# Narrow attention: both halves of a step's products with the values in front of the transposes

## The chip, the cores and the metric

The kernel runs on one core of one Trainium2 chip. The metric is device time in microseconds (us) of one execution, the median of three timed runs; lower is better. The engines are named as in the profile: PE (TensorE, matrix products and transposes), PEld (its weight loads), DVE (VectorE), ACT (ScalarE), POOL (GpSimd) and SP (SyncE, which issues the transfers).

## What is computed

Four blocks follow one another on x (8 batches, 256 tokens, 256 features): a gated cross attention with MLP (L0), an expert layer with self attention, cross attention and a two-way MLP (L1), a memory attention with a gate (L2), and the first block again with other weights (L3). The change touches the cross attention of L1 alone: 16 heads of width 8 over a context of 1601 rows.

```python
ci = rms_norm(hidden_states, ln_post_cross_w)
cq = heads(ci @ cq_w, NH, CHD)                 # 16 heads, width 8
ckv = encoder_outputs @ ckv_w                  # context: 8 x 1601 x 128
ck, cv = jnp.split(ckv, 2, axis=-1)
ck, cv = (heads(ck, NH, CHD), heads(cv, NH, CHD))
cctx = sdpa(cq, ck, cv, causal=False)          # softmax(q k^T / sqrt(8)) v
cctx = cctx.transpose(0, 2, 1, 3).reshape(b, l, CC)
hidden_states = hidden_states + cctx @ cdense_w
```

## The kernel before

The program is a row of phases; one of them, `narrow_attention_phase` (name `L1_cross`), is the subject. It works through 8 batches `b`, in each through 4 groups `j` of 4 heads, and in each group through 8 steps `s`: step `s` is one head `s % 4` for one half (128 rows) `s // 4` of the queries. That is 8 x 4 x 8 = 256 steps. Batches 1 to 6 are one hardware loop (`drive`, L1254), batch 0 and batch 7 are written out ahead of it and behind it. Each engine runs its own list of instructions in the order in which it is written, and the lists are tied by semaphores alone.

One step runs through three engines, and several steps are under way at once:

- PE makes the scores of step t in four banks `ps_s` (`scores`, L1363: 4 products of 402 columns), once DVE has read those of step t-1 (semaphore `maxed`).
- DVE takes the row maximum and adds the bias, from `ps_s` into `probs` (`rowmax`, L1514). ACT turns `probs` into exponentials in place (L1638).
- PE transposes the probabilities of step t-2 (`turn`, L1358), 128 columns at a time: 13 transposes in four pieces g = 0, 1, 2, 3 of 4, 4, 4 and 1. There are two banks for them, `ps_t[g % 2]`: pieces 0 and 2 go to one, 1 and 3 to the other. ACT copies pieces 0 and 1 to `pT` (`take`, L1614), DVE pieces 2 and 3 (L1520). `fills.wait_free` lets PE write a piece only when the piece before it in the same bank has been copied: piece 2 waits for ACT's copy of piece 0, piece 3 for ACT's copy of piece 1, and pieces 0 and 1 for DVE's copies of pieces 2 and 3 of the step before.
- PE multiplies the transposed probabilities of an earlier unit (4 heads, one half of the queries) with the values (`pv`, L1374). A unit has 13 tiles of the context, spread over four steps as parts of 4, 3, 3 and 3 tiles; each part is cut into a first and a second half: 2 and 2, or 1 and 2 tiles. A tile is 4 products of 32 columns of weights, one per head, which stand in 4 rows of the trace each as 2 records, 8 records a tile. The `pT` of units with even `s // 4` lie in the tiles `A` and `Bw`.

PE's list of one step is, in this order: scores; first half of `pv`; in some steps a product that makes the next batch's queries or keys (`make_q`, `make_k`, in the last group of a batch) or values (`make_v`, L1352, in steps 5, 6 and 7 of the first group; it also uses `ps_t`); `turn` 0 and 1; second half of `pv`; in steps 2 and 6 the `output` product (L1393), in step 4 the `spread_inverse` products (L1387; in step 0 they stand ahead of `turn` 0); `turn` 2 and 3. In the very first group of batch 0, steps 2 to 5 have no `pv`, so there `turn` 0 to 3 follow each other directly.

In the names of the rows the layer's number is left out: `L_cross_ps_t` is `ps_t` of this phase. `ident` is the unit matrix of the transposes.

Of the kernel before, what the change touches and what calls it, by code (L numbers as in the profile page):

```python
# [1139 lines left out]
def narrow_attention_phase(nc, st, io, name, heads, width):  # L1140
# [45 lines left out]
    with Phase(nc, name) as ph:  # L1186
# [145 lines left out]
        def _(pe):  # L1332
# [3 lines left out]
            def make_q(b):  # L1336
                for f in range(2):
                    ins = pe.matmul(ps_m[:, 0:Q], wq[:, f, :], st.XT[:, f, bass.ts(b, Q)], start=(f == 0), stop=(f == 1))
                ins.then_inc(q_made, 1)

            def make_k(i):
                c, w = EVEN_CHUNKS[i]
                pe.matmul(ps_m[:, 0:w], wk[:, :], ctx[:, c:c + w], start=True, stop=True).then_inc(k_made, 1)
# [7 lines left out]
            def make_v(g):  # L1351
                fill(g, lambda k, out: pe.matmul(out, ctx[:, k * P:min(k * P + P, S)], wv[:, :], start=True, stop=True))  # L1352

            def turn(b, g, r, kind):

                source = probs[(r - 2) % HG]
                fills.wait_free(pe, taken, b, (g, r), kind)
                fill(g, lambda k, out: pe.transpose(out, source[:, k * P:min(k * P + P, S)], st.ident[:, :]))  # L1358

            def scores(t, s, par):  # L1360
                qt, i = s // HG, s % HG
                for bank, (c, w) in enumerate(EVEN_CHUNKS):
                    ins = pe.matmul(ps_s[:, bank * BANK:bank * BANK + w], q_head[par][i][:, qt * P:(qt + 1) * P], k_mixed[par][:, c:c + w],  # L1363
                                    start=True, stop=True)
                ins.then_inc(scored, 1)

            def pv(j, qt, part, half):

                tiles = PV_TILES[part]
                for k in (tiles[:len(tiles) // 2], tiles[len(tiles) // 2:])[half]:  # L1370
                    w = min(P, S - k * P)
                    for i in range(HG):
                        c = (HG * j + i) * width
                        ins = pe.matmul(ps_u[i * PAD:(i + 1) * PAD, 0:P], v_sb[0:w, k, c:c + PAD],  # L1374
                                        pT[qt][i][0:w, k, :], start=(k == 0), stop=(k == KT - 1))
                if (part, half) == (len(PV_TILES) - 1, 1):
                    ins.then_inc(pv_done, 1)

            def wait_turned(b, r, part, kind):

                fills.wait_taken(pe, taken, b, (part, r), kind)

            def spread_inverse(m, qt):

                pe.wait_ge(inverted, m + 1)
                for i in range(HG):
                    ins = pe.matmul(ps_m[i * PAD:(i + 1) * PAD, Q:Q + P], inv[:, qt, i:i + 1].to_broadcast([P, PAD]),  # L1387
                                    st.ident[:, :], start=True, stop=True)
                ins.then_inc(inv_spread, 1)

            def output(m, j):
                pe.wait_ge(u_ready, m + 1)
                pe.matmul(ps_m[:, 0:D], u_sb[:, :], wo[:, j, :], start=True, stop=True).then_inc(out_made, 1)  # L1393

            def group(b, j, first, last):
                J, par = NJ * b + j, j % 2
                before = (j - 1) % NJ
                at_start = isinstance(b, int) and b == 0
                kind = "first" if at_start else "middle"
                making = j == NJ - 1 and not last  # L1400
                for s in range(TILES):
                    t, r = TILES * J + s, TILES * j + s
                    if s == 0:
                        pe.wait_ge(q_picked, HG * (J + 1))
                        pe.wait_ge(k_spread[par], 64 * (NJ // 2 * b + j // 2 + 1))
                    if not (first and s == 0):
                        pe.wait_ge(maxed, t)
                    scores(t, s, par)

                    if s < 2:  # L1410
                        part, unit = s + 2, (before, 0)
                        turned_in = (b, TILES * j - 3) if j else (b - 1, TILES * NJ - 3)
                    elif s < 6:
                        part, unit, turned_in = s - 2, (before, 1), (b, TILES * j + 1)
                    else:
                        part, unit, turned_in = s - 6, (j, 0), (b, TILES * j + 5)
                    if s in (2, 6) and not first:
                        pe.wait_ge(u_ready, 2 * J + s // 4 - 1)
                    if not first or s >= 6:
                        back_kind = "first" if isinstance(b, int) and b == 1 and turned_in[1] > r else kind  # L1420
                        wait_turned(*turned_in, part, back_kind)
                        pv(*unit, part, 0)

                    if s == 0:
                        if not (at_start and j < 2):
                            pe.wait_ge(x_added, 2 * J - 2)
                        if not first:
                            spread_inverse(2 * J - 2, 0)
                        if making:
                            make_q(b + 1)  # L1430
                    if 1 <= s < 5 and making:
                        if s == 1:
                            pe.wait_ge(q_ready, b + 2)
                            pe.wait_ge(ctx_loaded, 16 * (b + 2))
                        elif s == 3:
                            pe.wait_ge(x_added, 2 * J - 1)
                        else:
                            pe.wait_ge(k_ready, 4 * (b + 1) + s - 1)
                        make_k(s - 1)
                    if j == 0:  # L1440
                        for g in V_FILLS.get(s, ()):
                            fills.wait_free(pe, taken, b, ("V", g), kind)
                            make_v(g)
                    if not first or s >= 2:
                        pe.wait_ge(exped, t - 1)
                        turn(b, 0, r, kind)
                        turn(b, 1, r, kind)
                    if not first or s >= 6:
                        pv(*unit, part, 1)
                    if s == 2 and not first:  # L1450
                        if making:
                            pe.wait_ge(k_ready, 4 * (b + 1) + 2)
                        else:
                            pe.wait_ge(inv_taken, 2 * J - 1)
                        output(2 * J - 2, before)
                    if s == 4 and not first:
                        if making:
                            pe.wait_ge(k_ready, 4 * (b + 1) + 4)
                        else:
                            pe.wait_ge(x_added, 2 * J - 1)  # L1460
                        spread_inverse(2 * J - 1, 1)
                    if s == 6 and not first:
                        pe.wait_ge(inv_taken, 2 * J)
                        output(2 * J - 1, before)
                    if not first or s >= 2:
                        turn(b, 2, r, kind)
                        turn(b, 3, r, kind)
# [28 lines left out]
            for i in range(4):  # L1496
                if i == 0:
                    pe.wait_ge(q_ready, 1)
                else:
                    pe.wait_ge(k_ready, i)  # L1500
                make_k(i)
            drive(pe, group, finish)

        @block.vector
# [1155 lines left out]
```

## Time and profile before

| | before |
|---|---|
| three runs, us | 5981.07, 5995.4, 6029.56 |
| median, us | 5995.4 |
| span of the profiled execution, us | 5983.1 |
| narrow attention in it, us from the span's start | 2432 to 3493, of this 1061 |
| PE busy over the whole span | 5528.3 us, 92% |
| DVE, ACT busy over the whole span | 51%, 50% |

The profiled execution is at the fast end of the three runs. Times in rows are counted from its first instruction. A matrix product's end is modelled and products overlap in the pipeline, so the time from the start of one row to the start of the next tells more than the row's length.

### The profile page before, as it was taken

Reading aid. Unit: us, or ns where it says so; the run is one execution under the profiler, and the core shown is the slowest. Engines: PE = TensorE matmul, PEld = TensorE weight load, DVE = VectorE, ACT = ScalarE, POOL = GpSimd, SP = SyncE. Lnnn points to the kernel's source line nnn. Section 1 sums busy time; section 2 is a strip of 40 time slices with the busy share of each in tenths; the row PEclk is TensorE's granted clock in tenths of the full one; section 3 lists DMA queues with packets and bytes.
Section 4 is the critical chain, followed back from the end, with each engine's and each line's share of the span. In section 5 each row is a group of like instructions: output and inputs, shape, how many; then the busy total and the mean of one; then the engine's idle time right before and its main releaser. Section 6 shows DMA issues by size and latency. Waiting matters only on the chain. (4 is left out here: it accounts for less than half of the span.)

```text
span 5983.1 us, 115762 instructions
## 1 busy us (share of the span) xinstructions
PE 5528.3 (92%) x43160; PEld 4534.1 (76%) x43160; DVE 3035.7 (51%) x5324; ACT 2979.0 (50%) x5599; POOL 818.6 (14%) x1090
## 2 busy tenths in 40 slices
PE   7999999999998798799999969868999999999997
PEld 6888888888886576577777759547888888888886
DVE  3444444444444334577677756343444444444444
ACT  4554554554553455576666730234554454454552
POOL 1111111101101132111011132001101111111101
PEclk9999999999998899899999989988999999999998
DMA  1000000000000000121111100110000000000000
GB/s 50 8 1 8 8 1 8 8 1 8 1 1 15 24 0 0 43 46 33 33 45 33 34 30 0 69 38 26 8 1 8 8 1 8 8 1 8 1 1 28
DMA packets 32466, 98.18 MB, mean 16 GB/s; under 512 B 8320, under 2 KB 19840, under 8 KB 30848
## 3 DMA queue, kind: packets, MB, share of 16 engines
q1 hardware_dynamic: 32000, 91.43, 5.4%
q8 instruction: 358, 5.87, 0.4%
q14 instruction: 108, 0.88, 0.0%
HBM read 58.77 MB, written 2.10 MB: 10 GB/s over the span
## 5 line engine op out<-in xcount | busy, mean ns | idle before, releaser
L975 DVE CUSTOM_DVE_ANT_0 L_attn_probs<-L_attn_ps_s,L_attn_bias 128x1608 f32<-128x1608 f32 x512 | 938.5, 1833 | 942.7 <-PE L_attn_ps_t L838 933.5
L1075 ACT ACTIVATE L_attn_pT<-L_attn_ps_t 128x512 f32<-128x512 f32 (+1 forms) x1536 | 746.2, 486 | 1239.3 <-PE L_attn_ps_t L838 1239.3
L838 PE MATMUL L_attn_ps_t<-ident,L_attn_probs 128*128 128x128 f32 (+1 forms) x6656 | 1009.4, 277 | 18.2 <-DVE L_attn_pT L982 7.2
L838 PEld LDWEIGHTS L_attn_ps_t<-ident,L_attn_probs 128*128 128x128 f32 (+1 forms) x6656 | 752.0, 140 | 217.6 <-issue 136.2
L1098 ACT ACTIVATE L_attn_probs<-L_attn_probs,L_attn_negmax 128x1601 f32<-128x1601 f32 x512 | 832.0, 1625 | 2.6 <-DVE L_attn_negmax L975 2.6
L862 PE MATMUL L_attn_ps_u<-L_attn_pT,L_attn_v_sb 128*64 128x256 f32 (+1 forms) x6656 | 830.5, 387 | 0.0
L862 PEld LDWEIGHTS L_attn_ps_u<-L_attn_pT,L_attn_v_sb 128*64 128x64 f32 (+1 forms) x6656 | 433.1, 136 | 243.9 <-issue 45.5
L821 PE MATMUL L_attn_ps_s<-L_attn_ctx_hi,L_attn_g_hi 128*128 128x402 f32 x2048 | 509.8, 371 | 38.5 <-issue 31.5
L1514 DVE CUSTOM_DVE_ANT_0 L_cross_probs<-L_cross_ps_s,L_cross_bias 128x1608 f32<-128x1608 f32 x256 | 467.1, 1825 | 69.6 <-PE L_cross_ps_s L1363 49.3
L1358 PE MATMUL L_cross_ps_t<-ident,L_cross_probs 128*128 128x128 f32 (+1 forms) x3328 | 480.3, 283 | 22.4 <-DVE L_cross_v_sb L1520 19.4
L821 PE MATMUL L_attn_ps_s<-L_attn_ctx_lo,L_attn_g_hi 128*128 128x402 f32 x2048 | 468.2, 350 | 0.0
L821 PE MATMUL L_attn_ps_s<-L_attn_ctx_hi,L_attn_g_lo 128*128 128x402 f32 x2048 | 466.2, 349 | 0.0
L1358 PEld LDWEIGHTS L_cross_ps_t<-ident,L_cross_probs 128*128 128x128 f32 (+1 forms) x3328 | 368.2, 142 | 124.1 <-issue 76.5
L1638 ACT ACTIVATE L_cross_probs<-L_cross_probs,L_cross_negmax 128x1601 f32<-128x1601 f32 x256 | 418.5, 1635 | 26.8 <-DVE L_cross_negmax L1514 26.6
L982 DVE COPY L_attn_pT<-L_attn_ps_t 128x512 f32<-128x512 f32 x512 | 349.9, 683 | 120.4 <-PE L_attn_ps_t L838 120.4
L992 DVE TENSOR_TENSOR L_attn_g_lo<-L_attn_ps_m,L_attn_g_hi 128x256 fp32r<-128x256 f32 x256 | 108.8, 425 | 583.1 <-ACT L_attn_g_hi L1089 583.1
L821 PEld LDWEIGHTS L_attn_ps_s<-L_attn_ctx_hi,L_attn_g_lo 128*128 128x128 f32 x2048 | 386.5, 192 | 0.1
L821 PEld LDWEIGHTS L_attn_ps_s<-L_attn_ctx_lo,L_attn_g_hi 128*128 128x128 f32 x2048 | 384.8, 191 | 0.5
L1083 ACT ACTIVATE L_attn_v_sb<-L_attn_ps_t 128x512 f32<-128x512 f32 (+1 forms) x256 | 139.0, 543 | 494.1 <-PE L_attn_ps_t L852 494.1
L821 PEld LDWEIGHTS L_attn_ps_s<-L_attn_ctx_hi,L_attn_g_hi 128*128 128x128 f32 x2048 | 348.0, 192 | 42.6 <-issue 35.3
L777 POOL CAST L_attn_a_hi<-A 128x256 fp32r<-128x256 f32 x256 | 102.1, 399 | 1914.3 <-PE L_attn_ps_m L829 1913.3
L1363 PE MATMUL L_cross_ps_s<-L_cross_k_mixed,L_cross_q_head 128*128 128x402 f32 x1024 | 258.9, 375 | 37.6 <-issue 20.9
(276 smaller groups left out, 9133.2 us busy)
## 6 DMA issues: line engine op xcount, KB each, us to landing
L_attn_ctx_in<-in_ctxT SPq DMA_DIRECT2D x16, 804.0 KB, 4.5
L_cross_k_mixed<-L_cross_k_hi SPq DMA_DIRECT2D x64, 201.0 KB, 3.5
L_cross_k_mixed<-L_cross_k_lo SPq DMA_DIRECT2D x64, 201.0 KB, 4.3
memory_ctx<-in_ctx SPq DMA_DIRECT2D x8, 832.0 KB, 5.9
L_cross_ctx<-in_ctxT SPq DMA_DIRECT2D x8, 804.0 KB, 5.9
memory_ctxT<-in_ctxT SPq DMA_DIRECT2D x8, 804.0 KB, 4.3
A<-in_L_mlp_w SPq DMA_DIRECT2D x4, 1024.0 KB, 6.0
L_attn_mask_in<-in_mask SPq DMA_DIRECT2D x16, 200.5 KB, 4.4
```

Source lines behind the costliest of these rows:

```text
L821: ins = pe.matmul(ps_s[:, bank * BANK:bank * BANK + w], g, c_part[:, c:c + w], start=start, stop=stop)
L838: ins = pe.transpose(ps_t[g % 2][0:w, (k % 4) * P:(k % 4 + 1) * P], source[:, k * P:k * P + w], st.ident[:, :])
L862: ins = pe.matmul(ps_u[i * width:(i + 1) * width, 0:Q], v[0:w, k, head:head + width], pT[j % 2][i][0:w, k, :], start=(k == 0), stop=(k == ...
L975: dve.tensor_tensor_reduce(out=by_chunk(probs[qt]), in0=by_bank(ps_s), in1=by_chunk(bias), scale=-1.0, scalar=BIG, op0=ALU.add, op1=ALU.mi ...
L982: dve.tensor_copy(pT[j % 2][s // 2][:, 4:8, s % 2 * P:(s % 2 + 1) * P], ps_t[1][:, :].rearrange("p (k q) -> p k q", q=P)).then_inc(taken[1 ...
L1075: act.activation(pT[j % 2][s // 2][0:w, tiles[0]:tiles[-1] + 1, s % 2 * P:(s % 2 + 1) * P], ps_t[g % 2][0:w, 0:P * len(tiles)].rearrange(" ...
L1083: act.activation(v_sb[j // 2 % 2][0:w, 2 * part:2 * part + tiles, :], ps_t[0][0:w, 0:2 * P * tiles].rearrange("p (k c) -> p k c", c=2 * P) ...
L1098: act.activation(probs[qt][:, 0:S], probs[qt][:, 0:S], ACT.Exp, scale=-1.0, bias=negmax[:, qt:qt + 1], accum_out=rowsum[:, par, i, qt:qt + ...
L1358: fill(g, lambda k, out: pe.transpose(out, source[:, k * P:min(k * P + P, S)], st.ident[:, :]))
L1363: ins = pe.matmul(ps_s[:, bank * BANK:bank * BANK + w], q_head[par][i][:, qt * P:(qt + 1) * P], k_mixed[par][:, c:c + w], start=True, stop ...
L1514: dve.tensor_tensor_reduce(out=by_chunk(probs[i]), in0=by_bank(ps_s), in1=by_chunk(bias), scale=-SCALE, scalar=BIG, op0=ALU.add, op1=ALU.m ...
L1638: act.activation(probs[i][:, 0:S], probs[i][:, 0:S], ACT.Exp, scale=-1.0, bias=negmax[:, i:i + 1], accum_out=rowsum[:, qt, i:i + 1]).then_ ...
```

## The change

In every step that has `pv`, the second half of the part moves from behind `turn` 1 to a place right behind the first half, ahead of `make_q`, `make_k`, `make_v`, `turn` 0 and `turn` 1. No instruction is added or removed, no semaphore, buffer or size is changed, and the lists of the other engines are the same.

```diff
                         wait_turned(*turned_in, part, back_kind)
-                        pv(*unit, part, 0)
+                        for half in range(2):
+                            pv(*unit, part, half)
...
                         turn(b, 0, r, kind)
                         turn(b, 1, r, kind)
-                    if not first or s >= 6:
-                        pv(*unit, part, 1)
                     if s == 2 and not first:
```

PE's list at a plain step (step 3 of a later group, a part of 3 tiles) before: scores, the 4 products of the first half, pieces 0 and 1, the 8 products of the second half, pieces 2 and 3, the next scores.

```order
L1363 MATMUL L_cross_ps_s<-L_cross_k_mixed,L_cross_q_head 128x402 x4
L1374 MATMUL L_cross_ps_u<-L_cross_pT,L_cross_v_sb 32x128 x4
L1358 MATMUL L_cross_ps_t<-ident,L_cross_probs 128x128 x8
L1374 MATMUL L_cross_ps_u<-L_cross_pT,L_cross_v_sb 32x128 x8
L631 REGISTER_ALU
L1358 MATMUL L_cross_ps_t<-ident,L_cross_probs 128x128 x4
L1358 MATMUL L_cross_ps_t<-ident,L_cross_probs 65x128
```

The same step of PE's list in the changed kernel: the 12 products stand together, and nothing but a register operation is left between pieces 0, 1 and pieces 2, 3.

```order
L1363 MATMUL L_cross_ps_s<-L_cross_k_mixed,L_cross_q_head 128x402 x4
L1374 MATMUL L_cross_ps_u<-L_cross_pT,L_cross_v_sb 32x128 x12
L1358 MATMUL L_cross_ps_t<-ident,L_cross_probs 128x128 x8
L631 REGISTER_ALU
L1358 MATMUL L_cross_ps_t<-ident,L_cross_probs 128x128 x4
L1358 MATMUL L_cross_ps_t<-ident,L_cross_probs 65x128
```

PE's list at an output step (step 2 of a group, a part of 4 tiles) before, where the `output` product stands behind the second half.

```order
L1363 MATMUL L_cross_ps_s<-L_cross_k_mixed,L_cross_q_head 128x402 x4
L1374 MATMUL L_cross_ps_u<-L_cross_pT,L_cross_v_sb 32x128 x8
L1358 MATMUL L_cross_ps_t<-ident,L_cross_probs 128x128 x8
L1374 MATMUL L_cross_ps_u<-L_cross_pT,L_cross_v_sb 32x128 x8
L1393 MATMUL L_cross_ps_m<-L_cross_wo,L_cross_u_sb 128x256
L631 REGISTER_ALU
L1358 MATMUL L_cross_ps_t<-ident,L_cross_probs 128x128 x4
L1358 MATMUL L_cross_ps_t<-ident,L_cross_probs 65x128
```

The same output step in the changed kernel: the `output` product stays, and is now what stands between the two pairs of pieces.

```order
L1363 MATMUL L_cross_ps_s<-L_cross_k_mixed,L_cross_q_head 128x402 x4
L1374 MATMUL L_cross_ps_u<-L_cross_pT,L_cross_v_sb 32x128 x16
L1358 MATMUL L_cross_ps_t<-ident,L_cross_probs 128x128 x8
L1393 MATMUL L_cross_ps_m<-L_cross_wo,L_cross_u_sb 128x256
L631 REGISTER_ALU
L1358 MATMUL L_cross_ps_t<-ident,L_cross_probs 128x128 x4
L1358 MATMUL L_cross_ps_t<-ident,L_cross_probs 65x128
```

## Rows read from the trace of the kernel before

**Rows 1.** Busy time by stretch (us); the phase, a half-clock stretch, a stretch with waits

```profile
2432.00:3493.00 1061.00, 1004.51 (x11940) 761.54 (x11940) 763.92 (x1281) 742.54 (x1139) 112.29 (x124) 0.97 0.15 34
...
2823.30:2829.60 6.30, 5.37 (x44) 3.90 (x44) 1.84 (x2) 1.53 (x4) 3.63 (x4) 0.50 0.02 5
...
2849.00:2856.00 7.00, 5.88 (x78) 4.52 (x77) 3.62 (x6) 3.52 (x7) 0.00 (x0) 1.00 0.00 0
```

**Rows 2.** Timeline of PE, a plain step behind the end of a spread step

```profile
2907.64 0.64 PE L1374 MATMUL L_cross_ps_u<-L_cross_pT,L_cross_v_sb 128*32 128x128 f32 x16
2908.10 0.40 PE L1387 MATMUL L_cross_ps_m<-ident,L_cross_inv 128*32 128x128 f32 x8
2908.43 0.76 PE L1358 MATMUL L_cross_ps_t<-ident,L_cross_probs 128*128 128x128 f32 x5
2908.95 0.99 PE L1363 MATMUL L_cross_ps_s<-L_cross_k_mixed,L_cross_q_head 128*128 128x402 f32 x4
2909.87 0.43 PE L1374 MATMUL L_cross_ps_u<-L_cross_pT,L_cross_v_sb 128*32 128x128 f32 x8
2910.22 1.09 PE L1358 MATMUL L_cross_ps_t<-ident,L_cross_probs 128*128 128x128 f32 x8
2911.25 0.65 PE L1374 MATMUL L_cross_ps_u<-L_cross_pT,L_cross_v_sb 128*32 128x128 f32 x16
2911.82 0.77 PE L1358 MATMUL L_cross_ps_t<-ident,L_cross_probs 128*128 128x128 f32 x5
2912.35 0.98 PE L1363 MATMUL L_cross_ps_s<-L_cross_k_mixed,L_cross_q_head 128*128 128x402 f32 x4
```

**Rows 3.** Timeline of ACT and DVE, the same plain step

```profile
2910.92 1.08 ACT L1614 ACTIVATE Bw<-L_cross_ps_t 128x512 f32<-128x512 f32 x2 [0.64 <-PE L_cross_ps_t L1358]
...
2910.13 1.83 DVE L1514 CUSTOM_DVE_ANT_0 L_cross_probs<-L_cross_ps_s,L_cross_bias 128x1608 f32<-128x1608 f32 x1
...
2912.52 0.88 DVE L1520 COPY Bw<-L_cross_ps_t 128x512 f32<-128x512 f32 x2 [0.19 <-PE L_cross_ps_t L1358]
```

**Rows 4.** Tile view of ps_t: shortest, median, longest ns, first and last start

```profile
L1358 PE MATMUL L_cross_ps_t<-ident,L_cross_probs x3328: 271/273/477, 2441.1 to 3486.1; 128*128 128x128 f32 x181, 128*65 128x128 f32 x15
L1614 ACT ACTIVATE L_cross_pT<-L_cross_ps_t x256: 588/597/606, 2459.4 to 3485.4; 128x512 f32<-128x512 f32 x128
```

**Rows 5.** Timeline of PE and ACT, the first group, pieces 0 to 3 with nothing between

```profile
2444.84 1.07 PE L1358 MATMUL L_cross_ps_t<-ident,L_cross_probs 128*128 128x128 f32 x8
2446.16 0.81 PE L1358 MATMUL L_cross_ps_t<-ident,L_cross_probs 128*128 128x128 f32 x5 [0.25 <-ACT A L1614]
...
2445.51 1.09 ACT L1614 ACTIVATE A<-L_cross_ps_t 128x512 f32<-128x512 f32 x2 [0.25 <-PE L_cross_ps_t L1358]
```

**Rows 6.** Timeline of PE, the end of an output step

```profile
2900.96 0.70 PE L1393 MATMUL L_cross_ps_m<-L_cross_wo,L_cross_u_sb 128*128 128x256 f32 x2
2901.50 0.71 PE L1358 MATMUL L_cross_ps_t<-ident,L_cross_probs 128*128 128x128 f32 x5
2901.96 0.80 PE L1363 MATMUL L_cross_ps_s<-L_cross_k_mixed,L_cross_q_head 128*128 128x402 f32 x3
```

**Rows 7.** Timeline of PE, ACT and DVE, steps that also make values

```profile
2848.76 0.66 PE L1358 MATMUL L_cross_ps_t<-ident,L_cross_probs 128*128 128x128 f32 x4 [0.24 <-ACT L_cross_v_sb L1614]
...
2851.93 1.16 PE L1352 MATMUL L_cross_ps_t<-L_cross_wv,L_cross_ctx 128*128 128x128 f32 x8
2854.21 1.06 PE L1358 MATMUL L_cross_ps_t<-ident,L_cross_probs 128*128 128x128 f32 x8 [1.12 <-DVE L_cross_v_sb L1520]
...
2860.24 0.66 PE L1358 MATMUL L_cross_ps_t<-ident,L_cross_probs 128*128 128x128 f32 x4 [1.33 <-DVE L_cross_v_sb L1520]
...
2848.11 0.60 ACT L1614 ACTIVATE L_cross_v_sb<-L_cross_ps_t 128x512 f32<-128x512 f32 x1 [0.29 <-PE L_cross_ps_t L1352]
...
2853.37 0.69 DVE L1520 COPY L_cross_v_sb<-L_cross_ps_t 128x512 f32<-128x512 f32 x1
```

**Rows 8.** Timeline of PE, a step at half clock

```profile
2826.94 1.97 PE L1358 MATMUL L_cross_ps_t<-ident,L_cross_probs 128*128 128x128 f32 x8
```

## Prediction

> **What bounds the kernel now.** I read the busy times by stretch first. Narrow attention is 1061 us of the span, and in it PE is busy 1004.5 us, DVE 763.9 and ACT 742.5 [rows 1]. So PE's list sets the time of this phase, and a change pays or costs what it does to the length of that list, waits included. The rest of the program, some 4,900 us, is not touched.
>
> Then the timeline of one plain step, a step with nothing in it but scores, `pv` and transposes. From the start of its scores at 2908.95 to the next scores at 2912.35 it lasts 3.40 us, and the starts of PE's rows cut it in five: scores 0.92, first half of `pv` (8 records) 0.35, pieces 0 and 1 (8 transposes) 1.03, second half (16 records) 0.57, pieces 2 and 3 (5 transposes) 0.53 [rows 2]. No row there has an idle remark: PE never waits.
>
> ACT and DVE in the same step: ACT starts its two copies at 2910.92 after 0.64 us of waiting for PE's transposes. DVE runs its row maximum from 2910.13 to 2911.96 and waits 0.19 us for piece 2 [rows 3]. Both follow PE, with time in hand.
>
> The important thing is a wait that is now covered. Piece 2 goes into the bank of piece 0, so it needs ACT's copy of piece 0. That copy starts 0.70 behind the first transpose (2910.22 to 2910.92) and takes 0.60 [rows 2 to 4], so the bank is free at 1.30. Piece 2 starts at 1.60 (2911.82) [rows 2]: the second half of `pv` fills exactly the time in which ACT empties the bank.
>
> **The change, step by step.** It removes nothing and moves the second half by three or more rows on PE's queue. It carries no transfer and passes no other queue.
>
> *What it saves.* A change between transposes (128 columns of weights) and `pv` (32 columns) costs PE time. Eight transposes last 1.09 and five 0.77, so one is worth 0.107, and the last of eight starts 1.09 - 0.27 = 0.82 behind the first, with 0.27 the median of one [rows 2, 4]. A ninth would start at 0.93, but the first product of `pv` starts at 1.03. On the way back, five transposes behind `output` last 0.71 [rows 6], behind `pv` 0.77 [rows 2]: another 0.06. And 8 further records cost 0.57 - 0.35 = 0.22 inside a run, while the half that stands alone costs 0.57 for its 16. So the 24 records in one run take 0.57 + 0.22 = 0.79, and a plain step without any wait would be 0.92 + 0.79 + 0.93 + 0.46 (pieces 2 and 3 without a restart, 2901.50 to 2901.96 [rows 6]) = 3.10, or 0.30 less.
>
> The Trainium skill, "TensorEngine Tiling (Array Packing)", section "Tiling Modes" under "Key Properties", says why: changing the tiling mode drains TensorE, changing the tile alone does not. The trace agrees: 128-column scores follow a transpose 0.03 behind its start (0.53 - 0.50), `pv` follows one 0.21 behind. By that rule alone the step would gain the 0.30.
>
> *What it costs.* The cover of ACT's copy goes. Piece 2 now stands right behind piece 1, at 0.93, and waits until 0.70 + 0.60, plus the time in which PE sees the copy's end. A step that makes values has that time: ACT's copy ends at 2848.11 + 0.60 = 2848.71 and the waiting transpose starts at 2848.76 [rows 7], 0.05. So 1.35. The trace of before even holds the new order once: in the first group, pieces 0 and 1 start at 2444.84 and pieces 2, 3 at 2446.16, held by ACT's copy, 1.32 later [rows 5]. I take 1.34, a stall of 0.41. Queued behind the waiting transpose are pieces 2, 3 and the next scores. Piece 3 waits for ACT's second copy, which ends at 0.70 + 1.08 = 1.78 [rows 3], seen at 1.83; piece 3 is due at 1.34 + 0.50 = 1.84, so it adds nothing.
>
> The new plain step: 0.92 + 0.79 + 1.34 + 0.53 = 3.58 against 3.40, **0.18 longer**. The others follow: DVE's row maximum ends at 2911.96, 3.01 behind its scores' start [rows 2, 3], and the next scores are due at 3.58, so DVE does not become the limit; ACT waits longer than before.
>
> Plain steps are s = 0, 1, 3, 5, 7 of 3 later groups in 8 batches (120) and s = 0, 1, 3 of the first group in 7 batches (21), 141 in all. Five of them (s = 0 behind the loop's jump back) run at half clock [rows 1, 8]; there 8 transposes take 1.97, ACT's copy is hidden behind piece 1, and the saved changes remain: I take -0.2 each. So 136 x 0.18 = +24.5 and 5 x -0.2 = -1.
>
> *Output steps* (s = 2, 6; 48 + 7 = 55). `output` stays between pieces 1 and 2 and covers the copy. Before: 0.92 + 0.57 + 1.03 + 0.57 + 0.54 + 0.46 = 4.09 [rows 2, 6]. After: 0.92 + 32 records 1.01 + transposes up to `output` + 0.54 + 0.46. No row shows a 128-column `output` behind a transpose; bounds are 0.85 (as scores follow) and 1.03 (as `pv` follows), and I take 0.93, as a further transpose would. Sum 3.86: -0.23, between -0.31 and -0.13. Piece 2 starts at 0.93 + 0.54 = 1.47, later than 1.34. 55 x -0.23 = -12.7.
>
> *Spread steps* (s = 4; 24 + 7 = 31). The spread products (0.33, 2908.10 to 2908.43 [rows 2]) put piece 2 at 1.03 + 0.33 = 1.36: no stall, and what is left is 0.92 + 0.79 + 1.36 + 0.52 = 3.59 against 0.92 + 0.35 + 1.03 + 0.46 + 0.33 + 0.52 = 3.61: -0.02, together -0.6.
>
> *Steps that make values* (s = 5, 6, 7 of the first group). In steps 6 and 7 PE already idles 1.12 and 1.33 waiting for DVE's copy of values [rows 7], and the second half now lies in that idle time. Step 7: piece 3 stood 0.59 (1.03 less four transposes) + 0.57 + 0.50 = 1.66 behind piece 1, and is now bound by ACT's copy at 1.34: -0.32, 8 times, -2.5. Step 6: 0.57 and the change of 0.10 go, but the values are ready 0.44 later, 2851.93 + 1.16 + 0.44 = 2853.53, while DVE was ready at 2853.37 [rows 7], so some 0.2 comes back: -0.47, 7 times, -3.3. Step 5: -0.32 by the same copy, +0.44 for the half put in front: +0.12, 7 times, +0.8.
>
> Sum: 24.5 - 1 - 12.7 - 0.6 - 2.5 - 3.3 + 0.8 = **+5.2 us**. The profiled execution would go from a span of 5983.1 to some 5988. It lies at the fast end of the three runs, whose median is 5995.4, so I forecast a median of **6000.5**. About 1%, 60 us, is what a measurement of this kernel can tell from no change.
>
> **The rivals.**
>
> *Faster: the stall doesn't come.* If ACT's copy freed the bank by 0.93, the 136 plain steps would gain 0.30 each instead of losing 0.18, 65 us more: 5995.4 + 5.2 - 65 = 5936. For it speak the 0.30 that the removed changes save and ACT's 0.64 of idle time. Against it: the copy waits for the transposes themselves, not for an idle ACT, and takes its 0.60; rows 5 show the stall [rows 5].
>
> *Slower: the clock.* PE would now idle some 0.4 us in over half of the steps. If the granted clock fell to its half level (1.2 GHz) for that, transposes would take 1.97 in place of 1.09 [rows 8], 1.8 times; a step of 3.10 without the stall becomes some 5.6, 2.2 more. Some 27 such steps make 1%; half of all 250 steps would give 6270. Against it: the stretch from 2849 to 2856, 5.88 us busy of 7 with a hole of 1.12, keeps a granted clock of 1.00 [rows 1, 7]. The clock fell only in the loop's jump, a far longer silence of PE. The Trainium skill, "TensorE: Matmul & The Clock Gate", section "A second HAM failure mode: psum-queue depth-cycling", describes just such short idling between groups of products as a cause of an oscillating clock; this trace speaks against it at this size of hole.
>
> *Slower: the release costs more.* Behind DVE's copy, which ends at 2853.37 + 0.69 = 2854.06, PE starts at 2854.21 [rows 7], 0.15 later and not 0.05. With 0.15 the plain steps cost 0.28: +14 us, 6014, still within 1%. It decides only from a release of 0.45 on.
>
> **How the numbers follow.** Forecast 0.91, no stall 0.03, clock 0.03, a slow release 0.03. Within 1% are the forecast and most of the slow release: 0.94; faster 0.03, slower 0.03. The bounds on the sum are -0.08 and +0.10 on 55 output steps (-4.4, +5.5) and -0.05 and +0.10 of release on 136 steps (-7, +14): from 5989 to 6020. Three runs of one kernel spread by 14 us below and 34 above their median, and a median of three new ones moves by a part of that: the range is 5972 to 6034.
>
> **What would show it.** Right: in a plain step the rows of PE read scores, 24 records, 8 transposes, then 5 transposes with an idle remark of about 0.25 to ACT's copy, 1.34 behind the eight; 3.58 from scores to scores; output steps of about 3.86; DVE and ACT rows as long as before; the phase's stretch at 0.97 of the clock, as now. Wrong: pieces 2 and 3 at 0.93 (no stall), a clock of 0.50 outside the loop's jumps, or PE waiting for DVE's row maximum ahead of scores.

## The result, and the profile after

The changed kernel takes 6015.84 us against 5983.76 us for the kernel before (medians of 20 runs each), a ratio of 1.0049 with a 95% interval of 1.0032 to 1.0067: slower by some 19 to 40 us, which is within 1%. The forecast was 6000.5 us against a median of 5995.4, that is +5 us. The profiled execution has a span of 6007.9 us, 24.8 more than before. The sign is the one forecast, and the change stays within 1% as forecast; the size is not.

From the first scores of the phase to the last, 1044.94 us became 1072.55: **+27.6 us**, where the sum gave +5.2. I use this distance below, since the rest of the program, which is not touched, differs by up to 16 us between profiled executions (4933.6 to 4949.6 in the nine that there are).

The stretch of the phase in the changed kernel (columns: stretch, its length, busy us and instructions of PE, PEld, DVE, ACT and POOL, granted clock, transfer share, GB/s) answers the first line of [rows 1]:

```profile
2427.00:3515.60 1088.60, 992.42 (x11940) 769.12 (x11940) 760.85 (x1280) 728.50 (x1139) 112.29 (x124) 0.97 0.15 33
```

It is 27.6 us longer, with PE busy 12 us less: PE does its products faster and stands still more. The granted clock is 0.97 as before.

A plain step and the start of the next one, from PE's timeline (start us, length us, engine, line, operation, tiles, count, and in brackets idle time and what ended it), answers [rows 2]:

```profile
2880.41 0.86 PE L1374 MATMUL L_cross_ps_u<-L_cross_pT,L_cross_v_sb 128*32 128x128 f32 x24
2881.20 1.09 PE L1358 MATMUL L_cross_ps_t<-ident,L_cross_probs 128*128 128x128 f32 x8
2882.54 0.81 PE L1358 MATMUL L_cross_ps_t<-ident,L_cross_probs 128*128 128x128 f32 x5 [0.25 <-ACT A L1613]
2883.12 1.00 PE L1363 MATMUL L_cross_ps_s<-L_cross_k_mixed,L_cross_q_head 128*128 128x402 f32 x4
2884.05 0.86 PE L1374 MATMUL L_cross_ps_u<-L_cross_pT,L_cross_v_sb 128*32 128x128 f32 x24
```

The four parts of the new step can be read off: scores 0.93 (2883.12 to 2884.05), 24 products 0.79 (2880.41 to 2881.20), pieces 0 and 1 with the stall 1.34 (2881.20 to 2882.54), pieces 2 and 3 0.58 (2882.54 to 2883.12). Together 3.64, and the idle remark names ACT's copy.

ACT and DVE in the same step, answering [rows 3]:

```profile
2880.82 1.80 DVE L1513 CUSTOM_DVE_ANT_0 L_cross_probs<-L_cross_ps_s,L_cross_bias 128x1608 f32<-128x1608 f32 x1
2881.89 1.08 ACT L1613 ACTIVATE A<-L_cross_ps_t 128x512 f32<-128x512 f32 x2 [0.94 <-PE L_cross_ps_t L1358]
```

ACT's copies start 0.69 behind the first transpose and take 1.08 for the pair, as before; ACT only waits longer for them. DVE's row maximum ends at 2882.62, well ahead of the next scores. Neither engine's own work became the bound.

The tile view of ps_t, answering the second line of [rows 4] (shortest, median and longest ns, first and last start):

```profile
L1613 ACT ACTIVATE L_cross_pT<-L_cross_ps_t x256: 592/597/606, 2455.2 to 3508.2; 128x512 f32<-128x512 f32 x128
```

An output step, answering [rows 6]; scores to scores 2875.63 to 2879.48:

```profile
2875.63 0.99 PE L1363 MATMUL L_cross_ps_s<-L_cross_k_mixed,L_cross_q_head 128*128 128x402 f32 x4
...
2877.56 1.09 PE L1358 MATMUL L_cross_ps_t<-ident,L_cross_probs 128*128 128x128 f32 x8
2878.49 0.60 PE L1393 MATMUL L_cross_ps_m<-L_cross_wo,L_cross_u_sb 128*128 128x256 f32 x2
2878.93 0.79 PE L1358 MATMUL L_cross_ps_t<-ident,L_cross_probs 128*128 128x128 f32 x5
2879.48 0.45 PE L1363 MATMUL L_cross_ps_s<-L_cross_k_mixed,L_cross_q_head 128*128 128x402 f32 x1
```

It lasts 3.85, where 3.86 was worked out, and `output` follows the first transpose by 0.93, as taken. Inside, two terms missed and cancel: piece 2 stands 0.44 behind `output` (0.54 in the sum), and the next scores stand 0.55 behind piece 2 (0.46). There is no idle remark ahead of piece 2, 1.37 behind piece 0: `output` covers the first copy. From piece 0 to the next scores it is 1.92 here (2877.56 to 2879.48), and 1.92 in the plain step above (2881.20 to 2883.12); the reason follows with the experiments.

Steps that make values, answering [rows 7]: the waits for DVE's copy of values were 1.12 and 1.33, and are 0.88 and 0.82.

```profile
2861.20 1.06 PE L1358 MATMUL L_cross_ps_t<-ident,L_cross_probs 128*128 128x128 f32 x8 [0.88 <-DVE L_cross_v_sb L1519]
...
2866.49 1.09 PE L1358 MATMUL L_cross_ps_t<-ident,L_cross_probs 128*128 128x128 f32 x8 [0.82 <-DVE L_cross_v_sb L1519]
2867.83 0.32 PE L1358 MATMUL L_cross_ps_t<-ident,L_cross_probs 128*65 128x128 f32 x1 [0.25 <-ACT L_cross_pT L1613]
```

At half clock, behind the loop's jump, the 13 transposes stand in one row without a wait; ACT's copy is faster than piece 1 there, as in the forecast (with [rows 8]):

```profile
2833.64 3.13 PE L1358 MATMUL L_cross_ps_t<-ident,L_cross_probs 128*128 128x128 f32 x13
```

To see where the 27.6 us come from I took the start of the scores of all 256 steps from both traces, and the change of each step's length:

| steps | number | change each, us | sum, us | forecast, us |
|---|---|---|---|---|
| plain | 104 | +0.24 | +25.1 | +18.7 |
| plain, the last of a group inside the loop, or the loop's entry and exit | 14 | +0.46 | +6.4 | +2.5 |
| plain, the last of a batch, up to the loop's jump back | 5 | +1.23 | +6.1 | +0.9 |
| behind the jump (s = 0, 1) | 10 | -0.12 | -1.2 | -0.1 |
| plain, making keys (s = 3) | 7 | +0.06 | +0.4 | +1.3 |
| output, not making keys | 48 | -0.24 | -11.3 | -11.0 |
| output, making keys (s = 2 of the last group) | 7 | +0.28 | +1.9 | -1.6 |
| spread, not making keys | 24 | +0.03 | +0.6 | -0.5 |
| spread, making keys | 7 | +0.31 | +2.2 | -0.1 |
| making values (s = 5, 6, 7 of the first group) | 23 | -0.15 | -3.4 | -5.0 |
| the rest (the first six steps) | 6 | +0.11 | +0.7 | 0 |

The last column is the forecast's value for each kind (+0.18 for plain and so on) times the number. Three places hold the miss: the plain step is 0.06 longer than worked out, the ends of groups and of the loop cost more, and the steps that make keys got longer where I had them shorter.

### The profile page after: what moved, and what is told of

It reads as the page before. It is cut to its first block and busy times, and to the rows that moved or that the text cites. A ratio compares the mean times of both kernels' runs of the same rounds, so it can differ in the third digit from the quotient of the medians.

```text
span 6007.9 us, 115762 instructions
## 1 busy us (share of the span) xinstructions
PE 5514.6 (92%) x43160; PEld 4540.4 (76%) x43160; DVE 3031.6 (50%) x5324; ACT 2965.1 (49%) x5599; POOL 818.6 (14%) x1090
```

## The experiments

All are compared with the kernel before, run beside them on the same chip (median 5985.96 us for the first four, 5985.45 us for the other three). The edits of the first two are shown against the kernel before, those of the others against the changed kernel.

### One tile left behind pieces 0 and 1

```diff
-                for k in (tiles[:len(tiles) // 2], tiles[len(tiles) // 2:])[half]:
+                for k in (tiles[:len(tiles) - 1], tiles[len(tiles) - 1:])[half]:
```

The order of calls is that of the kernel before; only the cut differs, so that 2 (or 3) tiles go in front and one stays.

> Of a step's part only one tile stays behind pieces 0 and 1, the others stand in front (2 and 1 tiles, or 3 and 1, in place of 1 and 2, or 2 and 2). Theory (the loss is ACT's copy of piece 0 without cover, and PE's list losing its lead at the wait for piece 3): one tile and its two changes of tiling put piece 2 at 0.82 + 0.20 + 0.15 + 0.20 = 1.38 behind piece 0, just past the copy's 1.34, so a plain step stays at 3.39 to 3.42 us and the whole at 0 to +5 us against before. Rival (standing the products together, or putting work ahead of the transposes, costs by itself): half of the move gives about half of the loss, plain steps of 3.5 and some +14 us.

Measured: 5995.77 us, ratio 1.0025 [1.0000, 1.0050]; the phase is 8.2 us longer than before. The plain step is 3.41, output steps change by +0.01 and spread steps by +0.02. PE's timeline, a plain step, and then the end of a group inside the loop:

```profile
2881.66 1.09 PE L1358 MATMUL L_cross_ps_t<-ident,L_cross_probs 128*128 128x128 f32 x8
2882.68 0.42 PE L1374 MATMUL L_cross_ps_u<-L_cross_pT,L_cross_v_sb 128*32 128x128 f32 x8
2883.04 0.78 PE L1358 MATMUL L_cross_ps_t<-ident,L_cross_probs 128*128 128x128 f32 x5
2883.58 0.45 PE L1363 MATMUL L_cross_ps_s<-L_cross_k_mixed,L_cross_q_head 128*128 128x402 f32 x1
...
2897.58 0.78 PE L1358 MATMUL L_cross_ps_t<-ident,L_cross_probs 128*128 128x128 f32 x5
2898.49 0.45 PE L1363 MATMUL L_cross_ps_s<-L_cross_k_mixed,L_cross_q_head 128*128 128x402 f32 x1
```

One tile (0.36, 2882.68 to 2883.04) puts piece 2 at 1.38 behind piece 0 and takes the stall away: the plain steps are back, as the theory wanted. The total was still missed. At the end of a group the scores follow piece 2 by 0.91 instead of 0.53 (2890.35 to 2890.88 before, shown further on), so those steps stay 0.39 longer, and the jump's steps 1.40. So there is a second cost, which does not need the stall. In the plain step the next scores stand 1.92 behind piece 0 (2881.66 to 2883.58), the same distance as in the changed kernel, though piece 2 does not wait here.

### Both halves behind piece 1

```diff
-                        pv(*unit, part, 0)
...
                         turn(b, 1, r, kind)
                     if not first or s >= 6:
-                        pv(*unit, part, 1)
+                        for half in range(2):
+                            pv(*unit, part, half)
```

The waits that `pv` needs moved with it.

> Both halves stand together behind pieces 0 and 1, none in front of them: the same number of changes of tiling as in the changed kernel, but all products cover ACT's copy. Theory (a copy needs cover, a change of tiling costs 0.1 to 0.2): a plain step is 0.65 + 0.2 from the scores to piece 0, 0.82 + 0.20 + 0.59 + 0.20 to piece 2, 0.50 + 0.03 to the next scores, some 3.2 us in place of 3.39, and the whole 30 to 50 us faster than before. Rival (changes of tiling are free, or pieces 0 and 1, now earlier, wait for DVE's copies of pieces 2 and 3): plain steps of 3.39 or more, no gain.

Measured: 5982.52 us, ratio 0.9995 [0.9974, 1.0015]; the phase is 11.5 us shorter, a plain step 3.32. The expected 3.2 and -30 us were missed. PE and DVE in a plain step show why:

```profile
2871.72 0.98 PE L1363 MATMUL L_cross_ps_s<-L_cross_k_mixed,L_cross_q_head 128*128 128x402 f32 x4
2872.73 1.07 PE L1358 MATMUL L_cross_ps_t<-ident,L_cross_probs 128*128 128x128 f32 x8
...
2871.90 0.89 DVE L1519 COPY A<-L_cross_ps_t 128x512 f32<-128x512 f32 x2 [1.05 <-PE L_cross_ps_t L1358]
```

Piece 0 now follows the scores directly and needs the bank of the last step's piece 2. DVE's copy of that, the first of the two in the row, takes 0.69 (as the lone copy in [rows 7]) and ends at 2872.59, and piece 0 starts at 2872.73, 1.01 behind the scores' start where products follow by 0.92. The first half of `pv` had been covering DVE's copy, as the second covers ACT's. In the steps that make values the order costs: +0.44 in s = 6, +0.19 in s = 7.

### In front in output steps alone

```diff
+                        together = s in (2, 6) and not (making and s == 2)
+                        for half in range(2 if together else 1):
+                            pv(*unit, part, half)
```

> The change is made in output steps alone (s = 2 and 6), and there not in the seven that make keys before the output product; all other steps are as before. Theory: 48 steps without keys at -0.23 and 7 at -0.47 give -14 us against before, since the output product covers the copy; plain steps stay at 3.39. Rival (the loss isn't in the plain steps): the same or slower than before.

Measured: 5972.11 us, ratio 0.9971 [0.9947, 0.9995]; the phase is 15.0 us shorter. The output steps gain 0.25 each (x48, -11.8), step 6 of the first groups 0.43 (x8, -3.5), and plain, spread and group-end steps stay within 0.03 of before. The expectation of -14 held: each step keeps its price when its neighbours have the old order.

### ACT's two copies in the other order

```diff
-                        take_probs(b, 0, r, kind)
                         take_probs(b, 1, r, kind)
+                        take_probs(b, 0, r, kind)
```

This is the changed kernel with ACT copying piece 1 first, so that the copy that piece 2 waits for ends about one copy later.

> The changed kernel with ACT's two copies in the other order, piece 1 ahead of piece 0, nothing else. Theory (ACT's copy of piece 0 alone holds the plain step): piece 0's copy ends 0.93 later, at 2.22 behind the first transpose, so a plain step grows from 3.64 to about 4.5 us and the whole by some 180 to 210 us over the changed kernel. Rival (the step is set by PE's own work or by DVE): a growth of less than half of that.

Measured, in a single run: 6233.14 us; the phase is 210 us longer than in the changed kernel, a plain step 4.50. PE and ACT:

```profile
2976.23 1.09 PE L1358 MATMUL L_cross_ps_t<-ident,L_cross_probs 128*128 128x128 f32 x8
2978.50 0.77 PE L1358 MATMUL L_cross_ps_t<-ident,L_cross_probs 128*128 128x128 f32 x5 [1.18 <-ACT A L1613]
2979.02 0.43 PE L1363 MATMUL L_cross_ps_s<-L_cross_k_mixed,L_cross_q_head 128*128 128x402 f32 x1
...
2977.36 1.08 ACT L1613 ACTIVATE A<-L_cross_ps_t 128x512 f32<-128x512 f32 x2 [1.80 <-PE L_cross_ps_t L1358]
```

The copies end at 2978.44 and piece 2 starts at 2978.50, 0.06 later. The end of the copy of piece 0 sets when PE goes on, in the size expected: shown by moving the copy, not only by the idle remark. The scores here follow piece 2 by 0.52 (2978.50 to 2979.02), not 0.58, since the copy that piece 3 needs has long ended.

### The changed kernel with the old order at the ends of groups

```diff
+                        apart = s == 7 and j > 0
+                        for half in range(1 if apart else 2):
+                            pv(*unit, part, half)
...
+                    if (not first or s >= 6) and apart:
+                        pv(*unit, part, 1)
```

> The changed kernel with the order of before in the last step of every group but a batch's first. Theory: the group ends and the loop's jump became longer because piece 3's wait for ACT's copy holds TensorE's queue, so that the register instructions and the new code behind it are no longer run ahead of; with the product back in front of piece 3 there, the group ends in the loop fall by 0.45 us x12 and the loop's jumps by 1.2 us x5 to their durations before, and the phase is some 11 to 12 us shorter than with the whole change (+16 us against before instead of +27.6). Rival: the jump is longer for another reason (transfers, where the code lies, chance); then the jumps stay near +1.2 us and at most 5.5 us come back.

Measured: 6002.81 us, ratio 1.0025 [0.9999, 1.0051]; the phase is 13.1 us longer than before and 14.5 shorter than with the whole change, where 11 to 12 were expected. The group ends in the loop are back (+0.02 x12), and the jump's steps are 0.36 shorter than before (single ones vary by 0.7 us in the kernel before); the other steps keep the prices of the table above. Pieces 2 and 3 and the next scores at the end of a group, and then at the loop's jump, in the kernel before:

```profile
2890.35 0.77 PE L1358 MATMUL L_cross_ps_t<-ident,L_cross_probs 128*128 128x128 f32 x5
2890.88 0.80 PE L1363 MATMUL L_cross_ps_s<-L_cross_k_mixed,L_cross_q_head 128*128 128x402 f32 x3
...
2952.34 0.77 PE L1358 MATMUL L_cross_ps_t<-ident,L_cross_probs 128*128 128x128 f32 x5
2956.99 1.70 PE L1363 MATMUL L_cross_ps_s<-L_cross_k_mixed,L_cross_q_head 128*128 128x402 f32 x4 [3.88 <-issue]
```

In the changed kernel:

```profile
2897.32 0.81 PE L1358 MATMUL L_cross_ps_t<-ident,L_cross_probs 128*128 128x128 f32 x5 [0.25 <-ACT L_cross_pT L1613]
2898.09 1.00 PE L1363 MATMUL L_cross_ps_s<-L_cross_k_mixed,L_cross_q_head 128*128 128x402 f32 x4
...
2961.93 0.81 PE L1358 MATMUL L_cross_ps_t<-ident,L_cross_probs 128*128 128x128 f32 x5 [0.25 <-ACT L_cross_pT L1613]
2968.07 1.03 PE L1363 MATMUL L_cross_ps_s<-L_cross_k_mixed,L_cross_q_head 128*128 128x402 f32 x2 [5.33 <-issue]
```

And with the old order at the ends of groups:

```profile
2889.14 0.76 PE L1358 MATMUL L_cross_ps_t<-ident,L_cross_probs 128*128 128x128 f32 x5
2889.66 0.82 PE L1363 MATMUL L_cross_ps_s<-L_cross_k_mixed,L_cross_q_head 128*128 128x402 f32 x3
...
2952.92 0.76 PE L1358 MATMUL L_cross_ps_t<-ident,L_cross_probs 128*128 128x128 f32 x5
2957.99 1.32 PE L1363 MATMUL L_cross_ps_s<-L_cross_k_mixed,L_cross_q_head 128*128 128x402 f32 x4 [4.31 <-issue]
```

From piece 2 to the next scores it is 0.53, 0.77 and 0.52 at the group's end, and 4.65, 6.14 and 5.07 at this jump. In between PE's sequencer works on three register instructions that compute what the next group waits for (L1404, L1405, L1407). The trace records the first of them 0.23 behind piece 2's start before, 0.48 in the changed kernel, 0.23 again here and 0.45 with one tile behind piece 1. Counted from piece 0 that is 1.83 in all four, the time at which ACT's second copy releases piece 3 (1.78 + 0.05): the sequencer, which can be ahead of PE's work, gets to them when piece 3's wait ends. The last of the three comes 0.2 later and the scores another 0.1, so they stand 2.12 behind piece 0 before, in the changed kernel and here. Before, PE's transposes last as long anyway. In the changed kernel they would be through at 1.87 (1.34 + 0.53), and the 0.46 by which piece 0 stands later is lost in full. In the plain, output and spread steps of the changed kernel's loop a single such instruction (L1407) stands there, at the same 1.83, and the scores follow it by 0.09: that is the 1.92 found above. With one tile the three instructions take longer, and the scores stand at 2.29; why stays open.

Two controls bear this out. The four group ends outside the loop have a single instruction there, and take 0.59 in place of 0.77 in the changed kernel. With ACT's copies swapped, piece 2 waits far longer, but piece 3 has long been released, and the end of a group lasts 4.50, no more than a plain step there; PE in that kernel:

```profile
2996.70 0.77 PE L1358 MATMUL L_cross_ps_t<-ident,L_cross_probs 128*128 128x128 f32 x5 [1.18 <-ACT L_cross_pT L1613]
2997.23 0.99 PE L1363 MATMUL L_cross_ps_s<-L_cross_k_mixed,L_cross_q_head 128*128 128x402 f32 x4
```

So it is the wait of piece 3 and not the stall of piece 2 that makes the group ends longer.

Over the five jumps the last step of a batch lasts 7.81 us before and 9.04 in the changed kernel, on average. Of these +1.23, 0.46 is what every group end in the loop loses. The rest, 0.77, is in the jump itself: the sequencer comes to the loop's end (L1254) 1.83 behind piece 0 in both kernels, but from the branch, 0.1 later, to the first record of the next pass it takes 4.29 before and 5.06 in the changed kernel. From piece 2 to the next scores the mean over the jumps is 4.53 to 5.19 in the six kernels in which piece 3 is released well before it is due in that step (4.95 before, by 0.26; 4.53 and 4.84 with the late order, 4.57 and 5.19 with the old one, 5.14 with the copies swapped) and 5.77, 5.98 and 6.34 in the three in which it is released at about the time at which it is due; single jumps overlap (4.18 to 5.96 against 5.26 to 6.40). So the order in that step decides, and the rival, a jump that is longer for a reason of its own, falls. How a wait that ends at 1.83 in both makes the jump behind it longer in one is not shown.

### The changed kernel with the old order in two steps that make keys

```diff
+                        apart = making and s in (2, 4)
+                        for half in range(1 if apart else 2):
+                            pv(*unit, part, half)
```

> The changed kernel with the order of before in steps 2 and 4 of the groups that make the next batch's keys. Theory: in these steps the output and the spread wait for the keys' copies, and the second product, moved away, had covered that wait; with it back, these 14 steps are as long as before (-0.28 x7 and -0.31 x7 against the whole change, some -4 us in the phase, too little to see in the time). Rival: the keys' copies come later because the product stands ahead of the keys' matmuls in step 1 and 3 too; then these steps stay longer than before by more than 0.1 us each.

Measured, in a single run: 6007.98 us; the phase is 22.6 us longer than before. The 14 steps are as long as before (+0.01 each), the other kinds keep the prices of the table: the theory held. What these steps wait for stands in the changed kernel's timeline, PE and DVE in an output step that makes keys:

```profile
2939.92 1.04 PE L1358 MATMUL L_cross_ps_t<-ident,L_cross_probs 128*128 128x128 f32 x8
2941.29 0.70 PE L1393 MATMUL L_cross_ps_m<-L_cross_wo,L_cross_u_sb 128*128 128x256 f32 x2 [0.33 <-DVE L_cross_k_lo L1536]
...
2940.66 0.57 DVE L1536 TENSOR_TENSOR L_cross_k_lo<-L_cross_ps_m,L_cross_k_hi 128x402 fp32r<-128x402 f32 x1 [0.42 <-ACT L_cross_k_hi L1628]
```

In these steps `output` shares the bank ps_m with the keys, and waits for the keys' last copy (`k_ready`), which ends at 2941.23. `output` starts at 2941.29, 1.37 behind piece 0 instead of 0.93. Before, the second half stood in this time.

### Each step its best order

```diff
+                    if (s in (2, 6) and not (making and s == 2)) or (j == 0 and s == 7):
+                        ahead = 2
+                    elif making and s in (3, 4):
+                        ahead = 1
+                    else:
+                        ahead = 0
```

`ahead` is the number of halves in front of piece 0; the others stand behind piece 1.

> The order is chosen step by step by what the runs before it showed: both halves in front in the output steps that make no keys, and in steps 6 and 7 of a batch's first group; the order of before in steps 3 and 4 of a group that makes keys; both halves behind piece 1 in all other steps. If each step keeps the change that it had in those runs (output -0.24 x48 = -11.8, step 6 of the first group -0.43 x8 = -3.5, step 7 -0.17 x8 = -1.4, plain -0.07 x104 = -7.4, spread -0.07 x24 = -1.7, output with keys -0.24 x7 = -1.7, group ends and the loop's jump -3.4, step 5 -1.0), the phase from the first scores to the last is some 30 us shorter than before, and the time some 5955 us. Rival: a step's price depends on the order of its neighbours, above all where an order with both halves in front follows one with both behind; then the steps next to such a border are longer than in the pure orders, and half or more of the 30 us is lost: 5970 us or more.

Measured: 5951.21 us, ratio **0.9948 [0.9934, 0.9961]**; the phase is 35.2 us shorter than before. This beats both kernels, and the prices of the pure orders add up (-30 expected); what is more than that is mostly steps behind the jump (-3.1), which vary between executions. A plain step behind an output step, on PE and then on DVE:

```profile
2861.40 0.99 PE L1363 MATMUL L_cross_ps_s<-L_cross_k_mixed,L_cross_q_head 128*128 128x402 f32 x4
2862.35 1.06 PE L1358 MATMUL L_cross_ps_t<-ident,L_cross_probs 128*128 128x128 f32 x8
2863.35 0.86 PE L1374 MATMUL L_cross_ps_u<-L_cross_pT,L_cross_v_sb 128*32 128x128 f32 x24
2864.14 0.76 PE L1358 MATMUL L_cross_ps_t<-ident,L_cross_probs 128*128 128x128 f32 x5
...
2861.51 0.89 DVE L1533 COPY A<-L_cross_ps_t 128x512 f32<-128x512 f32 x2 [0.82 <-PE L_cross_ps_t L1358]
```

The 24 products in one run keep their saving and cover ACT's copies; piece 2 stands 1.79 behind piece 0. DVE's copy of piece 2 ends at 2862.20 here (0.69 behind 2861.51), 0.80 behind the scores' start instead of 0.87, and piece 0 stands at 0.95 instead of 1.01: it moves with that copy, as the run with both halves behind piece 1 had it.

## Why the prediction was right in kind and short in size

**The time: inside the range in part by luck.** The phase grew by 27.6 us, and the bounds of the sum allowed -6 to +25 around its +5.2. That 6015.84 still lies in the 5989 to 6020 that these bounds gave comes from the starting point: the median of three runs, 5995.4, is 11.6 us above the 5983.76 of twenty. From 5983.76 the bounds reach 5978 to 6008.

**The stall: right.** Piece 2 at 1.34, an idle remark of 0.25 to ACT's copy, 0.05 from the copy's end to PE's start. Swapping ACT's copies moved it as expected, and one tile as cover took it away. But it is not what ends the new step.

**What the run of 24 saves: right.** 0.79 for the 24 records and 0.93 from the first transpose to `output`; the 3.85 of an output step against 3.86 holds two misses that cancel. The Trainium skill, "TensorEngine Tiling (Array Packing)", section "Key Properties", gives the reason that I drew on, the drain at a change of mode; the rows after agree, with 0.93 where 128-column work follows transposes and 1.02 (2881.66 to 2882.68) where 32-column products do.

**Pieces 2 and 3: the mis-sized term.** The sum took 0.53 for them, from steps without a wait, with the words that piece 3's wait "adds nothing", because it was due 0.01 after its release. It measured 0.58. The sum let ACT's first copy end the step (1.34 + 0.53 = 1.87 behind piece 0); what ends it is the second copy, whose release at 1.83 the next scores follow by 0.09. Piece 3 itself starts no later than worked out; what stands behind it comes late, the register instruction L1407 and the weight loads. The weight loads (PEld) of pieces 2 and 3 and of the next scores in the changed kernel, then before:

```profile
2882.54 0.62 PEld L1358 LDWEIGHTS L_cross_ps_t<-ident,L_cross_probs 128*128 128x128 f32 x5 [0.49 <-ACT A L1613]
2883.11 0.67 PEld L1363 LDWEIGHTS L_cross_ps_s<-L_cross_k_mixed,L_cross_q_head 128*128 128x128 f32 x4
```

```profile
2875.86 0.53 PEld L1358 LDWEIGHTS L_cross_ps_t<-ident,L_cross_probs 128*128 128x128 f32 x5 [0.20 <-issue]
2876.36 0.68 PEld L1363 LDWEIGHTS L_cross_ps_s<-L_cross_k_mixed,L_cross_q_head 128*128 128x128 f32 x4
```

The five loads take 0.62 instead of 0.53, and the load for the scores begins 0.57 behind the first instead of 0.50. With copies swapped, where piece 3 does not wait, 0.52 came back. Whether the register instruction or the weight loads hold the scores of a plain step no run takes apart. 0.06 on 104 steps is 6.4 us of the miss.

**What is queued behind the wait: the step that failed.** The prediction names pieces 2, 3 and the next scores as what stands behind the waiting transpose, and left out the register instructions and the loop's branch. They stand behind piece 3's wait, so the "adds nothing" left them out too. Before, PE's own transposes hid them; in the changed kernel they are what the next scores wait for. That is +0.22 more than in a plain step at each of 14 ends, and +0.99 more at each of five jumps (0.22 and another 0.77 in the jump), 8 us together; the kernel with the old order in those steps alone got it back. At the jump the trace shows only that PE is not issuing (5.33 against 3.88). What takes longer there, the fetch of the loop's code or something else, no run took apart.

**Steps that make keys: missed.** I put the 7 output steps of the last groups with the other 48 and the 7 spread steps with the other 24. The code has `k_ready` there in place of another wait; the second half covered it. -1.7 forecast, +4.1 measured.

**Values: nearly right.** Step 6 -0.41 against -0.47 and step 5 +0.19 against +0.12; step 7 -0.17 against -0.32, because in the loop it is also the end of a group: there the scores follow piece 3 by 0.30, and in the two batches outside the loop, where the step changed by -0.24 and -0.28, by 0.10.

**The rivals.** No stall: refuted by the idle remark in all 136 plain steps at full clock. The clock: refuted; with a stall of 0.41 us (0.25 of it idle by the trace) in more than half of the steps the phase's granted clock is 0.97 as before, and half clock is found only in the phase's first steps and behind the loop's jumps, in both kernels. The Trainium skill, "TensorE: Matmul & The Clock Gate", section "A second HAM failure mode: psum-queue depth-cycling", would have made short repeated idling a danger; this trace shows none of it at this size of hole. The slow release: PE follows ACT's copy by 0.05, so a time near its 6014 was reached for another reason than the one that I gave it.

## What to carry to other kernels

Before two pieces of work are joined, ask what each was covering: here the first half covered DVE's copy, the second ACT's copies and, in a few steps, a copy on another path, and the best order differs from step to step. A wait can cost more than its idle time: what stands behind it on that engine's queue, weight loads, register instructions and a loop's branch among them, loses its lead. That showed where only one transpose stood between the wait and the next work (piece 3), and not behind a longer wait with five (piece 2 with the copies swapped). So price the last wait of a step, even one that seems just met, and let its cover end clearly after the release and not together with it. Price each kind of step by itself, those that differ by one wait in the code too.

## What the runs showed of the hardware that I had not expected

Register instructions behind a wait are recorded only from its release on, 1.83 behind piece 0 in four kernels, even where the trace shows no idle time ahead of the waiting transpose. A wait that PE reaches 0.05 after its release leaves a plain step nearly as it was (+0.02), while a group's end with three such instructions gets 0.39 longer and the step at a loop's jump 1.40. PE follows the end of DVE's copy of a transposed piece by 0.14 to 0.15 us (2872.59 to 2872.73, and [rows 7]), but DVE's last step of the keys by 0.06 (2941.23 to 2941.29) and ACT's copies by 0.05 to 0.06.
